# Attention scores from fp32 K and Q instead of three f16 terms

**Profile.** One profiled execution on the slowest core, in us unless ns is written; L12 is line 12 of the kernel. 1 busy time (PEld: TensorE's weight loads), 2 busy tenths in 40 slices (PEclk: granted clock), 3 DMA queues, 4 the chain that ended last, 5 costly groups with the idle time before them and its releaser, 6 DMA issues.

```text
span 2407.7 us, 45526 instructions
## 1 busy us (share of the span) xinstructions
PE 2290.2 (95%) x15176; PEld 1342.3 (56%) x15176; DVE 2111.7 (88%) x3789; ACT 1604.5 (67%) x2922; POOL 871.9 (36%) x847
## 2 busy tenths in 40 slices
PE   5899999999999999999999999999999999999854
PEld 2456655565555555555555556555555655565432
DVE  4668998999989899998999999899999989998886
ACT  5647666777766677776667767666776766677620
POOL 2302443332344333234433324443332444333343
PEclk9999999999999999999999999999999999999976
DMA  7010110011111001111000111100011110000000
GB/s 245 19 36 19 36 36 28 15 32 37 36 37 36 28 10 36 37 36 37 32 24 19 36 37 36 37 27 28 19 36 37 36 37 27 27 19 18 19 18 18
DMA packets 46332, 83.22 MB, mean 35 GB/s; under 512 B 9184, under 2 KB 9184, under 8 KB 45536
## 3 DMA queue, kind: packets, MB, share of 16 engines
q1 hardware_dynamic: 43440, 71.36, 9.0%
q10 hardware_dynamic: 2608, 8.39, 0.9%
HBM read 62.96 MB, written 16.78 MB: 33 GB/s over the span
## 4 chain that ended last, share of the span: by engine, by line
PE 71%; DVE 16%; issue 8%; ACT 4%; DMA 1%; POOL 0%; DVEq 0%; SPq 0%; ACTq 0%; POOLq 0%
PE gen L379 10%; PE gen L380 10%; PE gen L381 10%; PE gen L574 9%; PE pv_ps L458 8%; PE gen L565 8%; PE pT_ps L444 8%; PE sim_ps L432 5%; DVE nmax L967 3%; DVE late L1073 2%; DVE amaxc L1086 2%; DVE late L1077 2%; PE gen L470 1%; DVE late L1066 1%; DVE wT L926 1%
## 5 line engine op out<-in xcount | busy, mean ns | idle before, releaser
L1291 POOL TENSOR_SCALAR late<-late,cw,cb 128x256 f32<-128x256 f32 x512 | 432.3, 853 | 598.4 <-DVE late L1066 521.0
L1309 POOL TENSOR_TENSOR late<-late,sc 128x1024 f32<-128x1024 f32 x126 | 323.3, 2588 | 494.1 <-ACT sc L781 494.1
L709 ACT ACTIVATE probs<-sim_ps,nbias 128x512 f32<-128x512 f32 x512 | 346.8, 685 | 116.8 <-DVE nbias L971 116.4
L967 DVE TENSOR_REDUCE nmax<-sim_ps 128x2 f32<-128x1024 f32 x256 | 311.4, 1216 | 56.7 <-PE sim_ps L432 55.4
L715 ACT ACTIVATE probs<-probs,rinv 128x512 f32<-128x512 f32 x512 | 340.0, 716 | 16.3 <-DVE rinv L978 16.3
L725 ACT ACTIVATE pT<-pT_ps 128x1024 f32<-128x1024 f32 x256 | 260.9, 1019 | 121.0 <-PE pT_ps L444 117.2
L444 PE MATMUL pT_ps<-identf,probs 128*128 128x128 f32 x2048 | 277.2, 279 | 2.6 <-ACT probs L715 2.6
L565 PE MATMUL gen<-xqT,wT 128*128 128x256 bf16 x2048 | 269.2, 276 | 6.9 <-DVE late L1066 4.0
L444 PEld LDWEIGHTS pT_ps<-identf,probs 128*128 128x128 f32 x2048 | 227.2, 142 | 75.8 <-issue 51.8
L1073 DVE SCALAR_TENSOR_TENSOR late<-late,cw 128x256 f32<-128x256 f32 x512 | 241.8, 512 | 28.9 <-issue 28.6
L458 PE MATMUL pv_ps<-pT,v 128*64 128x256 f32 x2048 | 250.2, 387 | 0.0
(11 more groups left out here) (122 smaller groups left out, 4161.3 us busy)
## 6 DMA issues: line engine op xcount, KB each, us to landing
cin<-in_ctx SPq DMA_DIRECT2D x32, 512.0 KB, 3.4
xin<-in_x SPq DMA_DIRECT2D x32, 512.0 KB, 3.7
late<-in_x SPq DMA_DIRECT2D x32, 512.0 KB, 3.8
out<-late SPq DMA_DIRECT2D x64, 256.0 KB, 2.2
late<-in_L_ffn_w ACTq DMA_DIRECT2D x1, 4096.0 KB, 17.8
wT<-in_L_xattn_Wkv SPq DMA_DIRECT2D x1, 2048.0 KB, 11.8
late<-in_L_ffn_w ACTq DMA_DIRECT2D x1, 2048.0 KB, 8.8
wT<-in_L_ffn_w ACTq DMA_DIRECT2D x1, 2048.0 KB, 8.3
```

The source lines that it names most:

```text
L709: nc.scalar.activation(probs[:, s % 2, h, :], sim_ps[:, h, :], ACT.Exp, bias=nbias[:, s % 2, h:h + 1], scale=SIM_SC, accum_out=psums[:, s ...
L967: nc.vector.tensor_reduce(nmax[:, s % 2, :], sim_ps[:, :, :], AX.X, ALU.max, negate=True).then_inc(sig.max_ready, 1)
L1291: nc.gpsimd.tensor_scalar(y[:, c, :], u[:, j % 4, c % 2, 1:S + 1], cw[:, c, 1:2], cb[:, c:c + 1], ALU.mult, ALU.add) \
```

**Starting point.**

| | before |
|---|---|
| median time | 2409.92 us |
| profiled execution, its own time | 2409.45 us |
| its span | 2407.7 us |
| TensorE busy, matmuls | 2290.2 us (95%) |
| VectorE busy | 2111.7 us (88%) |
| ScalarE busy | 1604.5 us (67%) |
| GpSimd busy | 871.9 us (36%) |

**Computes.**

```python
scale = D_HEAD ** (-0.5)
q = ln @ Wq
kv_input = jnp.concatenate([xn, ln], axis=-2)
k, v = jnp.split(kv_input @ Wkv, 2, axis=-1)
q, k, v = (heads(q), heads(k), heads(v))
q = q / scale
sim = jnp.einsum('bhid,bhjd->bhij', q, k)
sim = sim - jax.lax.stop_gradient(jnp.max(sim, axis=-1, keepdims=True))
attn = jax.nn.softmax(sim, axis=-1)
out = jnp.einsum('bhij,bhjd->bhid', attn, v)
return out @ Wout
```

**Modification.** K and Q are written once, as fp32, by the copies that ScalarE already makes; the scale of the scores goes into these copies. VectorE's low halves and its scaling of the row maximum fall away, and the exponential reads the maximum directly. Each head's scores are one fp32 matmul of 512 columns in place of three f16 ones. Projections, maximum, exponential, transposition and the product with V stay as they are.

```diff
-SIM_SC = DH ** 0.5 / X_SC ** 2
+K_OUT = 1.0 / (X_SC * W_SC)
+Q_OUT = DH ** 0.5 / (X_SC * W_SC)
...
-                for i, (qq, kk) in enumerate(((q_h, k_h), (q_h, k_l), (q_l, k_h))):
-                    for h in range(2):
-                        r = slice(DH * h, DH * h + DH)
-                        mm = nc.tensor.matmul(sim_ps[:, h, :], qq[k][r, pair, qt * P:(qt + 1) * P], kk[k][r, pair, :],
-                                              start=(i == 0), stop=(i == 2))
+                for h in range(2):
+                    r = slice(DH * h, DH * h + DH)
+                    mm = nc.tensor.matmul(sim_ps[:, h, :], qf[k][r, pair, qt * P:(qt + 1) * P], kf[k][r, pair, :], start=True, stop=True)
                 mm.then_inc(sig.sim_psum, 1)
...
-                act.wait_ge(sig.nbias_ready, n + 1)
+                act.wait_ge(sig.max_ready, n + 1)
...
-                    nc.scalar.activation(probs[:, s % 2, h, :], sim_ps[:, h, :], ACT.Exp, bias=nbias[:, s % 2, h:h + 1], scale=SIM_SC,
+                    nc.scalar.activation(probs[:, s % 2, h, :], sim_ps[:, h, :], ACT.Exp, bias=nmax[:, s % 2, h:h + 1], scale=1.0,
...
-                nc.scalar.activation(k_h[par][:, j, :], bank("k", j), ACT.Copy, scale=1.0 / W_SC).then_inc(sig.k_hi, 1)
+                nc.scalar.activation(kf[par][:, j, :], bank("k", j), ACT.Copy, scale=K_OUT).then_inc(sig.k_ready, 1)
...
-                nc.vector.tensor_scalar(nbias[:, s % 2, :], nmax[:, s % 2, :], SIM_SC, None, ALU.mult).then_inc(sig.nbias_ready, 1)
...
-            def low(ps, lo, hi, hi_ready, count, done):
-
-                dve.wait_ge(hi_ready, count)
-                nc.vector.scalar_tensor_tensor(lo, ps, 1.0 / W_SC, hi, ALU.mult, ALU.subtract).then_inc(done, 1)
-
-            def k_lo_(t, j, par):
-                low(bank("k", j), k_l[par][:, j, :], k_h[par][:, j, :], sig.k_hi, DT * t + j + 1, sig.k_lo)
```

More of the change, by code:

```diff
@@ L106, in build @@
         x1 = late[:, o:o + 2 * TT * D].rearrange("p (r c n) -> p r c n", r=2, c=TT)
-        k16 = sb("k16", [P, 4, DT, 2 * S], F16)
-        k_h = [k16[:, 2 * i] for i in range(2)]
-        k_l = [k16[:, 2 * i + 1] for i in range(2)]
+        k32 = sb("k32", [P, 2, DT, 2 * S])
+        kf = [k32[:, i] for i in range(2)]
         v32 = sb("v32", [P, 2, KT, D])
-        q16 = sb("q16", [P, 4, DT, S], F16)
-        q_h = [q16[:, 2 * i] for i in range(2)]
-        q_l = [q16[:, 2 * i + 1] for i in range(2)]
+        q32 = sb("q32", [P, 2, DT, S])
+        qf = [q32[:, i] for i in range(2)]
         probs = sb("probs", [P, 2, 2, 2 * S])
@@ L133, in build @@
         nmax = sb("nmax", [P, 2, 2])
-        nbias = sb("nbias", [P, 2, 2])
         psums = sb("psums", [P, 2, 2])
@@ L192, in build @@
             k_psum = sem("k_psum")
-            k_hi = sem("k_hi")
-            k_lo = sem("k_lo")
+            k_ready = sem("k_ready")
             q_psum = sem("q_psum")
-            q_hi = sem("q_hi")
-            q_lo = sem("q_lo")
+            q_ready = sem("q_ready")
             v_psum = sem("v_psum")
@@ L201, in build @@
             max_ready = sem("max_ready")
-            nbias_ready = sem("nbias_ready")
             exp_done = sem("exp_done")
@@ L258, in build @@
             ("f1", 7, 3, sig.u_ready, FCH, 8), ("wo", 0, 2, sig.x1_ready, TT, 1), ("wo", 1, 2, sig.x1_ready, TT, 2),
[L259 to L263, removed]
+            ("q", 0, 0, sig.q_ready, 2, 1), ("k", 0, 0, sig.k_ready, DT, 1), ("v", 0, 0, sig.v_ready, KT, 1),
+            ("k", 1, 0, sig.k_ready, DT, 2), ("amax", 0, 3, sig.am2_ready, 1, 1), ("v", 1, 0, sig.v_ready, KT, 2),
+            ("k", 2, 0, sig.k_ready, DT, 3), ("s2", 0, 3, sig.sc2_ready, 1, 1), ("xqT", 0, 2, sig.xqT_ready, 1, 1),
+            ("d1", 0, 2, sig.dq1_ready, 1, 1), ("k", 3, 0, sig.k_ready, DT, 4), ("f1", 0, 2, sig.u_ready, FCH, 1),
+            ("f1", 1, 2, sig.u_ready, FCH, 2), ("f1", 2, 2, sig.u_ready, FCH, 3), ("q", 1, 0, sig.q_ready, 2, 2),
             ("f1", 3, 2, sig.u_ready, FCH, 4), ("f2", 0, 3, sig.out_ready, TT, 1), ("f2", 1, 3, sig.out_ready, TT, 2),
@@ L396, in weights @@
                     return
-                pe.wait_ge(sig.k_lo, 2 * DT)
-                pe.wait_ge(sig.q_lo, 2 * 2)
+                pe.wait_ge(sig.k_ready, 2 * DT)
+                pe.wait_ge(sig.q_ready, 2 * 2)
                 pe.wait_ge(sig.v_ready, KT + KT // 2)
@@ L424, in sim @@
                 if s == 0:
-                    pe.wait_ge(sig.k_lo, DT * (b + 1))
-                    pe.wait_ge(sig.q_lo, 2 * (b + 1))
+                    pe.wait_ge(sig.k_ready, DT * (b + 1))
+                    pe.wait_ge(sig.q_ready, 2 * (b + 1))
                 if due(2 * (UNITS * b + s)):
                     pe.wait_ge(sig.exp_done, 2 * (UNITS * b + s))
-                for i, (qq, kk) in enumerate(((q_h, k_h), (q_h, k_l), (q_l, k_h))):
-                    for h in range(2):
-                        r = slice(DH * h, DH * h + DH)
-                        mm = nc.tensor.matmul(sim_ps[:, h, :], qq[k][r, pair, qt * P:(qt + 1) * P], kk[k][r, pair, :],
-                                              start=(i == 0), stop=(i == 2))
+                for h in range(2):
+                    r = slice(DH * h, DH * h + DH)
+                    mm = nc.tensor.matmul(sim_ps[:, h, :], qf[k][r, pair, qt * P:(qt + 1) * P], kf[k][r, pair, :], start=True, stop=True)
                 mm.then_inc(sig.sim_psum, 1)
@@ L751, in kv_hi, with k_copy @@
                 nc.scalar.activation(kvT_h[:, 2 * part:2 * part + 2, tok], zT[:, j % 2, :, :], ACT.Copy).then_inc(sig.kvT_hi, 1)
-            def k_hi_(t, j, par):
+            def k_copy(t, j, par):
                 act.wait_ge(sig.k_psum, DT * t + j + 1)
@@ L756, in k_hi_, with q_copy @@
                     act.wait_ge(sig.sim_psum, UNITS * (t - 1))
-                nc.scalar.activation(k_h[par][:, j, :], bank("k", j), ACT.Copy, scale=1.0 / W_SC).then_inc(sig.k_hi, 1)
-            def q_hi_(t, j, par):
+                nc.scalar.activation(kf[par][:, j, :], bank("k", j), ACT.Copy, scale=K_OUT).then_inc(sig.k_ready, 1)
+            def q_copy(t, j, par):
                 act.wait_ge(sig.q_psum, 2 * t + j + 1)
@@ L762, in q_hi_ @@
                     act.wait_ge(sig.sim_psum, UNITS * (t - 1))
-                nc.scalar.activation(q_h[par][:, 2 * j:2 * j + 2, :], bank("q", j).rearrange("p (c n) -> p c n", c=2), ACT.Copy,
-                                     scale=1.0 / W_SC).then_inc(sig.q_hi, 1)
+                nc.scalar.activation(qf[par][:, 2 * j:2 * j + 2, :], bank("q", j).rearrange("p (c n) -> p c n", c=2), ACT.Copy,
+                                     scale=Q_OUT).then_inc(sig.q_ready, 1)
             def v_copy(t, j, par):
@@ L837, in iteration @@
                 if a:
-                    q_hi_(t, 0, par)
+                    q_copy(t, 0, par)
                 if d:
@@ L842, in iteration @@
                 if a:
-                    k_hi_(t, 0, par)
+                    k_copy(t, 0, par)
                 if at(t, 0):
@@ L857, in iteration @@
                 if a:
-                    k_hi_(t, 1, par)
+                    k_copy(t, 1, par)
                 if b:
@@ L863, in iteration @@
                     v_copy(t, 1, par)
-                    k_hi_(t, 2, par)
+                    k_copy(t, 2, par)
                 if at(t, 0):
@@ L880, in iteration @@
                 if a:
-                    k_hi_(t, 3, par)
+                    k_copy(t, 3, par)
                 if at(t, 0):
@@ L887, in iteration @@
                 if a:
-                    q_hi_(t, 1, par)
+                    q_copy(t, 1, par)
                 if b:
@@ L966, in scores_max @@
                 dve.wait_ge(sig.sim_psum, n + 1)
-                nc.vector.tensor_reduce(nmax[:, s % 2, :], sim_ps[:, :, :], AX.X, ALU.max, negate=True).then_inc(sig.max_ready, 1)
-                dve.wait_ge(sig.max_ready, n + 1)
                 if due(2 * (n - 1)):
                     dve.wait_ge(sig.exp_done, 2 * (n - 1))
-                nc.vector.tensor_scalar(nbias[:, s % 2, :], nmax[:, s % 2, :], SIM_SC, None, ALU.mult).then_inc(sig.nbias_ready, 1)
+                nc.vector.tensor_reduce(nmax[:, s % 2, :], sim_ps[:, :, :], AX.X, ALU.max, negate=True).then_inc(sig.max_ready, 1)
             def sums_inverse(t, s):
@@ L990, in kv_lo @@
                     .then_inc(sig.kvT_lo, 1)
-            def low(ps, lo, hi, hi_ready, count, done):
-                dve.wait_ge(hi_ready, count)
-                nc.vector.scalar_tensor_tensor(lo, ps, 1.0 / W_SC, hi, ALU.mult, ALU.subtract).then_inc(done, 1)
-            def k_lo_(t, j, par):
-                low(bank("k", j), k_l[par][:, j, :], k_h[par][:, j, :], sig.k_hi, DT * t + j + 1, sig.k_lo)
-            def q_lo_(t, j, par):
-                low(bank("q", j).rearrange("p (c n) -> p c n", c=2), q_l[par][:, 2 * j:2 * j + 2, :], q_h[par][:, 2 * j:2 * j + 2, :],
-                    sig.q_hi, 2 * t + j + 1, sig.q_lo)
             def residual(t, j, par):
@@ L1165, in iteration @@
```

(12 more changed lines are left out.)

**Estimate beforehand.** TensorE, busy 74.6 us of a 75 us mid-kernel stretch, was taken to set the time. Scores at +46 us, a possible slower entry without size and a few us back were summed to about +50 us: 2460 us, range 2435 to 2490.

**After the run.** Run time went up by 2.2%.

The changed kernel takes 2464.49 us (median of four runs, 2462.77 to 2464.91) against 2410.51 us for the kernel before in the same session: a ratio of 1.0223, with a 95% interval of 1.021 to 1.0235. That is 54 us slower.

The account below looks back on a forecast made before the run.

Parts of the forecast that it names:

- TensorE sets the time, and its extra work reaches the end almost in full: Mid-kernel, TensorE is busy 74.6 us of 75, so changes to its own time reach the end almost in full.
- The two heads run side by side in fp32: In a unit's scores, two heads in different row halves overlap in fp32, as in the product with V.
- The way to a faster kernel that the prediction named: Product with V runs heads in sequence, fp32 scores overlap them: 0.53 us per unit, about 2350 us; faster by over 0.2%: 0.14.
- The opposite error that it named: In the scores, fp32 heads in different rows overlap partly or not at all, costing up to 1.1 us per unit.
- +0.18 us per unit, +46 us in all: TensorE's fp32 scores take 4 x 0.235 = 0.94 us against 0.76: 0.18 us more per unit, +46 us for 256.
- a slower entry: In TensorE's scores, a slower entry for fp32 weights could add some time; no size given.
- The lighter VectorE gives back only a few us, at the ramp and the drain, and takes no time from TensorE in the middle: Removing 187 us of VectorE work saves nothing mid-kernel; the shorter scores-to-exponential chain returns a few us at ramp and drain.
- The sum of about +50 us: Whole kernel: TensorE's +46 us, possible slower entry and a few us back from VectorE were put at about +50 us.

**Why the prediction was right, and which terms were mis-sized.**

The forecast was 2460 us with a range of 2435 to 2490, and the kernel took 2464.49. The direction and the main cause were right: **the kernel is 54 us slower because TensorE, which is busy almost without a break, takes about 1.06 us for a unit's scores in fp32 where three f16 terms took 0.76 us, and there are 256 units.** With this part alone, and VectorE's low halves still worked out, the kernel took 2482.28 us, 72 us over the kernel before; with VectorE's work cut in both kernels, the step from three f16 terms to fp32 cost 74.8 us.

- *TensorE sets the time, and its extra work reaches the end almost in full.* Right. The group of the scores grew by 77.7 us in the changed kernel's profile, and 72 to 75 us of extra time was measured for the fp32 scores.
- *The two heads run side by side in fp32.* Right. With both heads taken from the same rows, the unit took 1.91 us and the kernel 2680.07 us. The way to a faster kernel that the prediction named (heads that had run one after the other and would now overlap) would have given about 0.53 us per unit; the profile shows 1.06. The opposite error that it named, no overlap of the heads, is what that run looks like. The Trainium skill's page "TensorEngine Tiling (Array Packing)", under Performance Considerations, counts a contraction of 64 rows as a case for two row tiles, and 1.06 against 1.91 us agrees. The Trainium skill's page "FP8 and Floating Point Precision", under TensorE Precision Notes, has a true fp32 product as four passes through the array; 0.85 us for 512 columns against 0.22 us for an f16 or bf16 matmul of 512 columns agrees.
- *+0.18 us per unit, +46 us in all.* Too small: 0.30 us in the chain, and 72 us measured with this part alone. The mis-sized term is the price of an fp32 product. It was taken from the product with V as 1.88/8 = 0.235 us per 256 columns, which spreads that block's fixed time over eight products. A block of scores has the fixed time too but only the columns of four such products: 2 x 0.425 us of columns and about 0.21 us fixed. For f16 the same reckoning gives 3 x 0.22 us and 0.10 us fixed. So about 0.19 us of the 0.30 is columns and about 0.11 is the larger fixed part. The prediction allowed in words for "a slower entry" and gave it no size; it is about 0.1 us per unit.
- *The lighter VectorE gives back only a few us, at the ramp and the drain, and takes no time from TensorE in the middle.* Too small, and in the wrong place. With VectorE's work cut and the three f16 terms kept, the kernel took 2389.67 us, 20.5 us less than before; with the work kept under fp32 scores it took 17.8 us more than the change. Of the 20.5 us, 5.9 came at the ramp, 13.9 between the first and the last matmul of the first feed-forward product, and 0.7 behind it. The step that failed was to put the middle at nothing because TensorE is busy for 74.6 us of 75. Between 200 and 2200 us the kernel before lists 10.2 us of waits of TensorE and the kernel with the lighter VectorE 1.4 us (without 4.7 us with no releaser, nearly all before a product of which its trace lacks records); the rest of the gain there came out of time that the profile counts as busy.
- *The sum of about +50 us.* Near, in part by luck. The two terms, +46 us and a few us back, do not make 50 without the entry that got no size. Both terms were too small and they have opposite signs: +72 and -20.5 make +51.6, and +54 was measured.

What stays open is why the block of scores has a fixed part. It did not grow when each score product was cut into two of 256 columns, so it is not paid at each start. In that kernel the block's four pairs of records take 0.32, 0.22, 0.21 and 0.32 us to the next start. So about 0.1 us lies at the first pair and about 0.1 us behind the last. The f16 block of the kernel before has only the latter: 0.22, 0.22 and 0.31 us (start us, us, what).

```profile
1206.01 0.39 PE L432 MATMUL sim_ps<-k,q 64*128 64x512 f16 x2
1206.23 0.38 PE L432 MATMUL sim_ps<-k,q 64*128 64x512 f16 x2
1206.45 0.38 PE L432 MATMUL sim_ps<-k,q 64*128 64x512 f16 x2
1206.76 0.39 PE L379 MATMUL gen<-wo_h,oT_h 128*128 128x512 f16 x1
```

What is paid at the first pair goes with the length of the weight loads. Three blocks show this (durations in ns: least, median, most): f16 scores and the product with V in the kernel before, fp32 scores in the changed kernel.

```profile
L432 PEld LDWEIGHTS sim_ps<-k,q x6: 93/94/97, 1214.7 to 1214.9; 64*128 64x128 f16 x6
L432 PE MATMUL sim_ps<-k,q x6: 376/376/388, 1214.7 to 1215.1; 64*128 64x512 f16 x6
...
L458 PEld LDWEIGHTS pv_ps<-pT,v x16: 132/137/138, 1215.4 to 1216.8; 128*64 128x64 f32 x16
L458 PE MATMUL pv_ps<-pT,v x16: 379/379/430, 1215.4 to 1217.0; 128*64 128x256 f32 x16
```

```profile
L426 PEld LDWEIGHTS sim_ps<-k,q x4: 183/184/186, 1226.8 to 1226.9; 64*128 64x128 f32 x4
L426 PE MATMUL sim_ps<-k,q x4: 589/641/693, 1226.8 to 1227.4; 64*128 64x512 f32 x4
```

The longest records are those of the first pair. They are 0.01, 0.05 and 0.10 us longer than the shortest, with loads of 0.09, 0.14 and 0.18 us. That fits a first load that isn't hidden, but no run changed the load alone.

**What to carry to other kernels.**

Fewer matmul instructions is not less TensorE time: one fp32 matmul in place of three f16 terms cost 40% more per unit here (1.06 against 0.76 us), and on an engine that is busy all the time that is what counts. When a block's price is taken over from a longer block, split it into a part that goes with columns and a fixed part first. And an engine that is shown as 99% busy can still hold short waits: cutting VectorE's 187 us of work gave about 20 us back, about 14 of them in the middle, where the profile listed only 10 us of waits in 2000.

**What the runs showed of the hardware that was not expected.**

- Cutting each fp32 score product into two of 256 columns cost nothing (2463.27 against 2464.49 us, 1.06 us per unit in both), although the weight loads of the scores doubled to 2048.
- VectorE's rounding of 128x1024 fp32 to bf16 took 754 ns on average before and 1160 ns in the changed kernel, with not a word of it changed. It stayed at 748 ns where only VectorE's work was cut and was 1145 ns where only the scores were made fp32. The mean hides two kinds: the median is 682 ns before and 683 after, and in the changed kernel 29 of 128 take over 1.5 us, most of them 2.6 us; before it was one. All 29 start while a GpSimd multiplication of 128x1024 fp32 runs, and all end 0.55 us after it ends. Before, 28 roundings start 0.02 to 0.14 us ahead of such a multiplication and take about 0.68 us. One of each (start us, us, what), before and after:

```profile
742.11 0.68 DVE L1058 TENSOR_SCALAR late<-late 128x1024 bf16<-128x1024 f32 x1
742.12 7.73 POOL L1309 TENSOR_TENSOR late<-late,sc 128x1024 f32<-128x1024 f32 x3
```

```profile
756.62 2.35 POOL L1276 TENSOR_TENSOR late<-late,sc 128x1024 f32<-128x1024 f32 x1
756.92 2.60 DVE L1037 TENSOR_SCALAR late<-late 128x1024 bf16<-128x1024 f32 x1
```

So the order of the two starts, which the longer scores shift, goes with the slow rounding; no run moved it by itself. VectorE had time to spare, and nothing shows that these 52 us reach the total.
